# A language-model tower: another PSUM bank and order in the token stage, decode blocks moved in the ternary FFN

## The chip, the cores and the metric

The kernel runs on one core of a Trainium2 chip. Its time is the device time of one execution in microseconds (us), the median of 3 runs. Five engines work side by side, each with its own list of instructions: TensorE (PE in the profile), VectorE (DVE), ScalarE (ACT), GpSimd (POOL) and SyncE (SP), which here only issues DMA transfers. Each engine takes its instructions strictly in the order of its list; engines wait for one another on semaphores.

## The reference, cut to what matters

```python
# x: 8 sequences of 256 token ids. D = 512, so 2048 tokens x 512 features.
enc = one_hot(x, 512) + sinusoidal_pe            # token stage
for wq, wk in layers:                            # 4 layers, 512x128 weights
    sims = (enc @ wq) @ (enc @ wk).T / sqrt(128) # per sequence, causal mask
    enc = softmax(sims) @ enc
h = enc
h = h + attn(layernorm(h))      # RWKV: mix each token with the one before it,
                                # three 512 -> 2048 products, a scan over time, 2048 -> 512
h = h + ffn(layernorm(h))       # weights rounded to -1, 0, 1 times one scale, exact gelu
h = h + moba(layernorm(h))      # 16 heads, attention over the best blocks
h = h + lut_ffn(layernorm(h))   # weights are lut[index], 16 entries; silu(gate) * up
```

where the mixed inputs of the RWKV part are `xk = h * mix_k + h_shifted * (1 - mix_k)`, and the same for v and r.

## The kernel before, in words

Five stages follow one another: token stage, RWKV, FFN, MoBA attention, LUT FFN. All is written instruction by instruction. The order on each engine is the order in which the code of that engine calls its helpers; no scheduler moves anything. Products with fp32 accuracy are made of fp16 pairs: a value x is kept as a high half hi = fp16(x), made by ScalarE, and a low half lo = fp16(x - hi), made by VectorE or GpSimd, and TensorE makes three passes (hi·hi, hi·lo, lo·hi).

**Token stage.** 16 units, one for each pair (layer l, chunk c) of 4 layers and 4 chunks of 512 tokens (two sequences each). Their order is the diagonal one: (0,0), (0,1), (1,0), (0,2), (1,1), (2,0), (0,3), and so on to (3,3). A unit does, on TensorE: q and k projections (`tok_project`), scores (`pe_scores`, L251 and L253), transposes of the probabilities (`pe_transpose_probs`, L261); for l < 3 the product E·W of the chunk with the next layer's weights in two halves (`tok_ew`, b = 0 and 1, 24 matmuls each, L408); for l > 0 the product of encoding and probabilities in transposed form (`tok_pt`, L424 to L428), and for l = 1 and 2 the same product in row form, which the next layer reads (`tok_pr`, L438 to L442, here called pr); for l = 3 the output of the chunk (`tok_out`, L468). Between these stand ScalarE's and VectorE's steps: q and k as hi/lo halves (L266/L270, L274/L278), row maxima, exponentials, normalization, and hi/lo halves of every product (for pr: L1546 and L1649; for E·W: L1463 and L1569). PSUM has eight banks. E·W half 0 lies in bank 6, half 1 in bank 7; the pr product lies in banks 6 and 7 too; the scores lie in banks 2 and 3; the outputs of chunks 0 and 1 lie in 6, 7, 2, 3.

Beside this, each unit splits one of 16 pieces of RWKV weights: SP loads it to `stg` (two halves), ScalarE makes the high halves (`rw_split_act`, L1386, 2 instructions), GpSimd the low halves (`rw_split_pool`, L1393, 4 instructions), SP stores the piece to DRAM. In eight units ScalarE also sums absolute values of FFN weights (`tok_act_abs`, L1497) for the ternary scale. After the last chunk's layer, `mix_dve` and `mix_act` (L1355, L1362, L1370, L1379) make the 12 mixed inputs of the first chunk (e = 0 to 11) for RWKV: y by VectorE, hi by ScalarE, lo by VectorE. Output tiles pass through `h` (`tok_act_out`), and LayerNorm of chunk 0 runs at unit 12 (LN_UNIT).

The RWKV stage begins (L678) when its first weights, loaded from DRAM again by `load_rw(0)`, are there.

**FFN stage.** 64 steps t, 16 for each chunk (k = t mod 16): a projection (L929), gelu, and four steps later the second product (L946). Its weights come in 8 pieces over SP (`load_ff`, L1722) and are made ternary by GpSimd (L1051, L1055, L1059, 12 instructions a piece). LayerNorm statistics of the next chunk run beside it.

**Decode blocks.** 48 blocks of VectorE work (L820 to L842; about 6.6 us each) turn indices into weights for the LUT stage; each is loaded and stored by SP (L1777, L1785). 39 stand in the RWKV stage and 9 in the FFN stage, at the steps t listed in `FF_DEC`. On SP's queue the store of a block waits until the block is done, and everything behind it in that queue waits too.

## Time and profile before

| | us |
|---|---|
| median of 3 runs (lowest, highest) | 2463.64 (2461.04, 2465.51) |
| profiled execution | 2462.3 |
| its span in the trace | 2460.3 |
| TensorE busy | 2323.6 |
| VectorE busy | 1654.4 |
| ScalarE busy | 788.6 |
| GpSimd busy | 376.2 |
| token stage, to the first RWKV matmul | 283.66 |

The mean granted TensorE clock is 0.981 of full. The profiled execution stands 1.3 us under the median, and 2.0 us of it lie outside the span. TensorE is busy for 94% of the span; what a change can win lies where it is not, or where it runs at the lower clock. Busy times are sums for one engine and overlap between engines; an engine's idle time counts only if the end of the kernel depends on it. In a row of a timeline, "xN" is a run of N instructions of one kind, and the bracket at its end tells how long the engine had been idle and which instruction released it.

### The profile page before, as it was taken

To read this page: it belongs to the slowest core of one execution; us is meant where nothing else is said; L and a number is where in the kernel's file an instruction comes from. 1 tells how busy PE (TensorE), PEld (TensorE's weight loads), DVE (VectorE), ACT (ScalarE), POOL (GpSimd) and SP (SyncE) were. 2 spreads that over 40 slices of the span, in tenths; PEclk is the share of its full clock that TensorE was granted. 3 is DMA by queue.
4 is the path that set the end of the run, shared out by engine and by line. 5 is a ranking of instruction groups with operands and counts; after the bars stand their busy time and mean duration, and the time that the engine had idled before them with its cause. 6 is when DMAs were issued, how large, how long until landed. Compare 5 with 4: busy or idle time off the path is not lost.

```text
span 2460.3 us, 32611 instructions
## 1 busy us (share of the span) xinstructions
PE 2323.6 (94%) x12610; PEld 1202.9 (49%) x12610; DVE 1654.4 (67%) x3165; ACT 788.6 (32%) x1683; POOL 376.2 (15%) x416
## 2 busy tenths in 40 slices
PE   5877799999999999889999999999999997999999
PEld 3666444444444444434455555555555554444444
DVE  6577599998999787676465555555555565778623
ACT  5576412122121113333343333333333332211111
POOL 2353100000000412630040004002100300411000
PEclk9898899999999999999999999999999998999999
DMA  4554623333332440200020001001100100100001
GB/s 161 171 172 171 227 92 114 125 121 114 122 120 86 163 165 33 78 31 19 27 69 1 1 1 69 1 2 35 35 1 1 52 1 1 56 1 1 1 1 69
DMA packets 50799, 166.71 MB, mean 68 GB/s; under 512 B 4048, under 2 KB 16976, under 8 KB 41680
## 3 DMA queue, kind: packets, MB, share of 16 engines
q1 hardware_dynamic: 50640, 164.56, 18.9%
q8 instruction: 103, 1.69, 0.3%
q14 instruction: 56, 0.46, 0.1%
HBM read 137.28 MB, written 27.26 MB: 67 GB/s over the span
## 4 chain that ended last, share of the span: by engine, by line
PE 80%; DVE 12%; ACT 4%; issue 2%; POOL 1%; DMA 1%; SPq 0%; DVEq 0%; ACTq 0%
PE ps L678 19%; PE ps L239 13%; PE ps L1289 7%; PE ps L690 7%; PE ps L1114 6%; PE ps L1101 6%; PE ps L571 4%; PE ps L929 3%; PE ps L946 3%; PE ps L1135 2%; PE ps L253 2%; PE ps L408 2%; PE ps L261 2%; PE ps L251 1%; PE ps L536 1%
## 5 line engine op out<-in xcount | busy, mean ns | idle before, releaser
L678 PE MATMUL ps<-planes 128*128 128x512 f16 x1224 | 270.0, 379 | 1.4 <-DVE work L735 1.4
L678 PE MATMUL ps<-planes,wa 128*128 128x512 f16 x1080 | 239.2, 380 | 5.2 <-DMA wa<-rw 5.2
L239 PE MATMUL ps<-planes,wa 128*128 128x512 f16 x840 | 201.5, 385 | 5.1 <-DVE planes L1576 5.1
L678 PEld LDWEIGHTS ps<-planes 128*128 128x128 f16 x1224 | 119.5, 98 | 143.4 <-DVE work L735 2.3
L239 PE MATMUL ps<-planes 128*128 128x512 f16 x768 | 180.9, 379 | 1.5 <-issue 1.5
L718 ACT ACTIVATE work<-work 128x512 f16<-128x512 f32 x64 | 40.3, 630 | 442.2 <-DVE work L751 442.2
L678 PEld LDWEIGHTS ps<-planes,wa 128*128 128x128 f16 x1080 | 106.0, 98 | 131.6 <-issue 7.5
L516 POOL TENSOR_TENSOR rstd<-rstd,half 128x4 f32<-128x4 f32 x16 | 17.1, 1071 | 871.1 <-DVE rstd L511 871.1
L294 ACT ACTIVATE ps<-ps,nmax 128x128 f32<-128x128 f32 x160 | 54.5, 341 | 295.4 <-DVE nmax L288 295.3
L833 DVE COPY_PREDICATED work<-work 128x1024 f32<-128x1024 int16 x144 | 120.4, 836 | 21.6 <-DVE work L833 0.8
L946 PE MATMUL ps<-wa,work 128*128 128x512 f16 x512 | 124.6, 387 | 9.0 <-DVE h L976 9.0
L815 DVE TENSOR_SCALAR work<-work,lutx,par 128x256 int32<-128x256 int32 x384 | 132.7, 421 | 0.0
L929 PE MATMUL ps<-planes,wa 128*128 128x512 f16 x512 | 126.0, 391 | 4.0 <-POOL wa L1059 4.0
L239 PEld LDWEIGHTS ps<-planes,wa 128*128 128x128 f16 x840 | 83.2, 99 | 93.2 <-issue 5.7
L1289 PE MATMUL ps<-planes 128*128 128x512 f16 x528 | 116.9, 379 | 2.6 <-DVE work L1327 2.6
L1289 PE MATMUL ps<-planes,wa 128*128 128x512 f16 x528 | 116.6, 379 | 0.0
L239 PEld LDWEIGHTS ps<-planes 128*128 128x128 f16 x768 | 75.1, 98 | 78.7 <-issue 1.7
L318 DVE TENSOR_TENSOR work<-ps,work 128x768 f16<-128x768 f32 x76 | 72.7, 956 | 47.4 <-ACT work L314 47.4
L1219 DVE TENSOR_TENSOR h<-ps,h 128x512 f32<-128x512 f32 x64 | 44.3, 692 | 83.5 <-PE ps L1114 76.9
L966 DVE TENSOR_TENSOR work<-work 128x512 f16<-128x512 f32 x64 | 49.1, 778 | 74.4 <-ACT work L962 74.4
L899 POOL TENSOR_SCALAR planes<-stg 128x512 f16<-128x512 f32 x44 | 30.9, 728 | 437.8 <-PE ps L1114 416.5
L301 DVE RECIPROCAL rinv<-rsum 128x4 f32<-128x4 f32 x80 | 14.2, 177 | 120.0 <-ACT ps L296 120.0
(193 smaller groups left out, 4442.3 us busy)
## 6 DMA issues: line engine op xcount, KB each, us to landing
planes<-rw SPq DMA_DIRECT2D x17, 2048.0 KB, 7.9
wa<-rw SPq DMA_DIRECT2D x15, 2048.0 KB, 7.3
stg<-in_rw_w SPq DMA_DIRECT2D x32, 512.0 KB, 3.8
stg<-in_ff_w SPq DMA_DIRECT2D x16, 1024.0 KB, 5.1
rw<-wa SPq DMA_DIRECT2D x16, 1024.0 KB, 7.0
stg<-in_mo_w SPq DMA_DIRECT2D x16, 1024.0 KB, 4.8
work<-in_glu_idx SPq DMA_DIRECT2D x48, 128.0 KB, 2.1
glu_dec<-work SPq DMA_DIRECT2D x48, 128.0 KB, 1.7
```

The lines of the kernel that those rows point to most:

```text
L239: mm = te.matmul(ps[:, bank, :], w(i, kt), x(j, kt), start=(kt == 0 and n == 0), stop=(kt == KT - 1 and n == 2))
L318: ve.tensor_tensor(pT[1].rearrange("p (b k) -> p b k", b=2), pT_view, pT[0].rearrange("p (b k) -> p b k", b=2), ALU.subtract).then_inc(pT_ ...
L571: mm = te.matmul(ps[:, bank, :], x, y, start=(m == 0), stop=(m == len(pairs) - 1))
L678: mm = te.matmul(ps[:, what, :], rw_w(q, what, i, kt, m), mix[what][j][:, kt, at:at + CH], start=(kt == 0 and z == 0), stop=(kt == KT - 1 ...
L690: mm = te.matmul(ps[:, 4 + j, :], oT[t % 4][x][:, j * P:j * P + P], rw_wo(q, y, m), start=(n == 0 and z == 0), stop=(n == HEADS - 1 and z ...
L815: return ve.tensor_scalar(dec_v[:, j, :].bitcast(I32), dec_idx, lutx[:, j:j + 1], lut[:, 2 * j:2 * j + 1], ALU.bitwise_and, ALU.bitwise_xor)
L833: ins = ve.copy_predicated(pairs[:, :, 0, :], mask, pairs[:, :, 1, :])
L929: mm = te.matmul(ps[:, t % 3, :], slot[:, at:at + P], tokT[x][:, kt, c * CH:c * CH + CH], start=(kt == 0 and x == 0), stop=(kt == KT - 1 a ...
L946: mm = te.matmul(ps[:, 4 + j, :], gT[t % FF_BUF][x][:, j * P:j * P + P], slot[:, PW + m * D:PW + m * D + D], start=(k == 0 and x == 0), st ...
L1101: mm = te.matmul(ps[:, bank, :], tokT[x][:, kt, tt * P:tt * P + P], halves(slot, 2)[y][:, kt * CH:kt * CH + CH], start=(kt == 0 and z == 0 ...
L1114: mm = te.matmul(ps[:, FB, :], x, y, start=(z == 0), stop=(z == len(pairs) - 1))
L1289: mm = te.matmul(ps[:, bank, :], glu_halves(g, piece)[i][:, at:at + P], tokT[j][:, kt, c * CH:c * CH + CH], start=(kt == 0 and z == 0), st ...
```

## The change

1. E·W half 0 goes to bank 2 (the scores' bank) in every unit whose predecessor has l > 0, else it stays in bank 6 (`ew_bank`). It waits there for the previous probabilities' normalization (`probs`), and no longer for pr's low half (`pr_lo`); that wait moves to half 1. The scores (`tok_scores`, new) write bank 3 first, and bank 2 only when E·W half 0 has been read (`ew_lo`). The outputs of chunks 0 and 1 use banks 6, 7, 3, 6.
2. The order in the token stage: at the start ScalarE's queue issues the first two weight loads, the rest of the token ids is loaded earlier, and the one-hot columns are made in another order; on ScalarE the split of a RWKV piece moves from the end of a unit to behind the copy of the transposed probabilities, the absolute sums move to behind q and k, the row encodings by a step; the LayerNorm transposes of chunk 0 stand behind the scores.
3. The mixed inputs of chunk 0 are spread over the last three units. VectorE makes the y, ScalarE the hi, and GpSimd the low halves of e = 3 to 11 (nine of twelve), all in front of its last RWKV split.
4. `load_rw(0)` is issued one piece earlier, in front of the last turn of the SP loop.
5. `FF_DEC` is (15, 23, 27, 31, 39, 43, 47, 55, 59) instead of (3, 15, 17, 21, 31, 34, 38, 47, 50), and SP loads `mo_w` pieces 0 and 1 in front of the store of the second block.

```diff
+        def ew_bank(u, b):
+            return 7 if b == 1 else 6 if u == 0 or TOK[u - 1][0] == 0 else 2
...
             if b == 0:
                 pe.wait_ge(enc_lo, KT * (c + 1))
                 pe.wait_ge(w_ready, l + 2)
+                if ew_bank(u, 0) == 2:
+                    pe.wait_ge(probs, u + 1)
+            else:
                 if u > LN_UNIT:
                     pe.wait_ge(ln_done, TPC)
                 if u > 0 and nth(*TOK[u - 1], (1, 2)) > 0:
                     pe.wait_ge(pr_lo, nth(*TOK[u - 1], (1, 2)))
+                if u in OUT_AT:
+                    pe.wait_ge(to_free, TPC * OUT_AT.index(u) + 2)
             if k > 0:
                 pe.wait_ge(ew_lo, 2 * k - 1 + b)
-            if u in OUT_AT:
-                pe.wait_ge(to_free, TPC * OUT_AT.index(u) + b + 1)
...
-        TO_BANK = [(6, 7, 2, 3), (6, 7, 2, 3), (6, 7, 0, 1), (6, 7, 4, 5)]
+        TO_BANK = [(6, 7, 3, 6), (6, 7, 3, 6), (6, 7, 0, 1), (6, 7, 4, 5)]
...
-        FF_DEC = (3, 15, 17, 21, 31, 34, 38, 47, 50)
+        FF_DEC = (15, 23, 27, 31, 39, 43, 47, 55, 59)
...
+        def mix_lo_pool(pool, e):
+            pool.wait_ge(mix_hi, e + 1)
+            ge.tensor_tensor(mix_dst(e, 1), mix_out(e), mix_dst(e, 0), ALU.subtract).then_inc(mix_lo, 1)
...
-        ABS_AT = (0, 1, 2, 3, 8, 10, 11, 13)
+        ABS_AT = (0, 1, 2, 3, 4, 10, 11, 13)
...
+        def tok_scores(pe, u, ew0):
+            pe.wait_ge(q_split, u + 1)
+            pe.wait_ge(k_split, u + 1)
+            for b in range(2):
...
+                    te.matmul(ps[:, 3, b * S:b * S + S], qs[i][:, t0 + P:t0 + S], ks[j][:, t0:t0 + S], start=(n == 0), stop=(n == 2))
+            if ew0:
+                pe.wait_ge(ew_lo, ew0)
+            for b in range(2):
...
+                    mm = te.matmul(ps[:, 2, b * P:b * P + P], qs[i][:, t0:t0 + P], ks[j][:, t0:t0 + P], start=(n == 0), stop=(n == 2))
+            mm.then_inc(scored, 1)
...
             for u in range(MU):
...
+                if u == MU - 2:
+                    mix_lo_pool(pool, 3)
+                if u == MU - 1:
+                    for e in range(4, 12):
+                        mix_lo_pool(pool, e)
                 rw_split_pool(pool, u)
...
             for j in range(RW_PIECES - 1):
+                if j == RW_PIECES - 2:
+                    load_rw(0)
...
             load_ff(7)
-            store_dec(i + 1)
             for k in range(2):
                 sp.wait_ge(w_ready, WR_MO + k - 1)
                 sp.dma_start(stg[:, k, :], a["mo_w"][k]).then_inc(stg_full[k], 16)
+            store_dec(i + 1)
             store_dec(i + 2)
```

First place: TensorE in unit 3, the unit (0,2), which follows the first unit with a pr product. `ps` is PSUM, `wa` holds the weights, `planes` the encodings. Before:

```order
L408 MATMUL ps<-wa,planes 128x256 [waits pr_lo,ew_lo,w_ready,enc_lo]
L408 MATMUL ps<-wa,planes 128x256 x23
L261 MATMUL ps<-ident,work 128x128 [waits probs,pt_lo]
L261 MATMUL ps<-ident,work 128x128 x5
L251 MATMUL ps<-work 128x128 [waits k_split,q_split]
L251 MATMUL ps<-work 128x128 x2
L253 MATMUL ps<-work 128x256 x3
L251 MATMUL ps<-work 128x128 x3
L253 MATMUL ps<-work 128x256 x3
L408 MATMUL ps<-wa,planes 128x256 [waits ew_lo]
L408 MATMUL ps<-wa,planes 128x256 x23
```

and now:

```order
L415 MATMUL ps<-wa,planes 128x256 [waits probs,ew_lo,w_ready,enc_lo]
L415 MATMUL ps<-wa,planes 128x256 x23
L262 MATMUL ps<-ident,work 128x128 [waits probs,pt_lo]
L262 MATMUL ps<-ident,work 128x128 x5
L1432 MATMUL ps<-work 128x256 [waits k_split,q_split]
L1432 MATMUL ps<-work 128x256 x5
L1438 MATMUL ps<-work 128x128 [waits ew_lo]
L1438 MATMUL ps<-work 128x128 x5
L415 MATMUL ps<-wa,planes 128x256 [waits ew_lo,pr_lo]
L415 MATMUL ps<-wa,planes 128x256 x23
```

The first run of 24 matmuls no longer waits for `pr_lo` but for `probs`; `pr_lo` stands at the second run, and between the two parts of the scores there is a new wait for `ew_lo`.

Second place: ScalarE around the same unit. L1386 (L1411 in the new code) is the split of a RWKV piece, L266 and L270 (L267, L271) are q and k. Before:

```order
L1492 ACTIVATE planes<-ps 128x2x384 [waits pt_ps]
L1546 ACTIVATE planes<-ps 128x2x384 [waits pr_ps]
L1386 ACTIVATE wa<-stg 128x1024 [waits rw32_in0,rw_stored0]
L1386 ACTIVATE wa<-stg 128x1024 [waits rw32_in1]
L266 ACTIVATE work<-ps 128x512 [waits q_ps]
L270 ACTIVATE work<-ps 128x512 [waits k_ps]
L1463 ACTIVATE h<-ps 128x2x256 [waits ew_ps]
L314 ACTIVATE work<-ps 128x768 [waits pT_ps]
L1463 ACTIVATE h<-ps 128x2x256 [waits ew_ps]
L294 ACTIVATE ps,rsum<-ps,nmax 128x128 [waits row_max]
```

and now:

```order
L1534 ACTIVATE planes<-ps 128x2x384 [waits pt_ps]
L1548 ACTIVATE planes<-ps 128x2x384 [waits pr_ps]
L267 ACTIVATE work<-ps 128x512 [waits q_ps]
L271 ACTIVATE work<-ps 128x512 [waits k_ps]
L1544 ACTIVATE planes<-work 128x512 [waits row32] x3
L1505 ACTIVATE h<-ps 128x2x256 [waits ew_ps]
L315 ACTIVATE work<-ps 128x768 [waits pT_ps]
L1411 ACTIVATE wa<-stg 128x1024 [waits rw32_in0,rw_stored1]
L1411 ACTIVATE wa<-stg 128x1024 [waits rw32_in1]
L1505 ACTIVATE h<-ps 128x2x256 [waits ew_ps]
L295 ACTIVATE ps,rsum<-ps,nmax 128x128 [waits row_max]
```

The two splits stood ahead of q and k; they now stand behind the copy of the transposed probabilities (L314, L315) and ahead of the second E·W copy (L1505) and the exponentials.

Third place: the queue of SyncE in the FFN stage. L1722 (L1799) is `load_ff`, L1777 and L1785 (L1856, L1864) load the indices of a decode block and store a decoded one, L1820 (L1898) loads MoBA weights. Before:

```order
L1811 DMA planes<-in_b 128x2x256 [waits rw_out]
L1722 DMA stg<-in_ff_w 128x2048 [waits w_ready]
L1777 DMA work<-in_glu_idx 128x256 [waits dec_chain]
L1785 DMA glu_dec<-work 128x256 [waits dec_chain]
L1722 DMA stg<-in_ff_w 128x2048 [waits w_ready]
L1777 DMA work<-in_glu_idx 128x256 [waits dec_chain]
L1785 DMA glu_dec<-work 128x256 [waits dec_chain]
L1820 DMA stg<-in_mo_w 128x2048 [waits w_ready] x2
L1777 DMA work<-in_glu_idx 128x256 [waits dec_chain]
```

and now:

```order
L1890 DMA planes<-in_b 128x2x256 [waits rw_out]
L1799 DMA stg<-in_ff_w 128x2048 [waits w_ready]
L1856 DMA work<-in_glu_idx 128x256 [waits dec_chain]
L1864 DMA glu_dec<-work 128x256 [waits dec_chain]
L1799 DMA stg<-in_ff_w 128x2048 [waits w_ready]
L1898 DMA stg<-in_mo_w 128x2048 [waits w_ready] x2
L1856 DMA work<-in_glu_idx 128x256 [waits dec_chain]
L1864 DMA glu_dec<-work 128x256 [waits dec_chain]
L1856 DMA work<-in_glu_idx 128x256 [waits dec_chain]
L1864 DMA glu_dec<-work 128x256 [waits dec_chain]
```

In both, the last FFN piece (the second L1722 or L1799) stands behind the store of the first decode block of this stage; that block was at t = 3 and is now at t = 15.

## Rows read from the trace of the kernel before

**Rows 1.** Stretches: start:end length, PE PEld DVE ACT POOL busy, PEclk, DMA share, GB/s.

```profile
0.00:284.00 284.00, 207.52 (x1699) 158.16 (x1700) 185.24 (x318) 174.28 (x344) 105.28 (x93) 0.91 0.50 172
284.00:955.00 671.00, 669.54 (x3142) 309.20 (x3141) 587.42 (x1191) 142.55 (x250) 44.50 (x54) 1.00 0.34 123
955.00:1225.00 270.00, 252.47 (x1163) 116.20 (x1162) 170.22 (x319) 97.95 (x150) 75.72 (x84) 0.96 0.12 41
```

**Rows 2.** Waits of TensorE, 0 to 284 us: total, times, longest.

```profile
PE ps L251 <- DVE work L278: 13.9, 8, 2.8
PE ps L1407 <- POOL wa L1855: 13.2, 1, 13.2
PE ps L408 <- DVE planes L1649: 8.1, 4, 2.8
...
PE ps L261 <- DVE work L307: 7.6, 3, 4.7
PE ps L424 <- DVE work L318: 6.7, 2, 6.2
PE ps L678 <- DMA wa<-rw: 5.2, 1, 5.2
```

**Rows 3.** Timeline of TensorE, token stage: start, duration, instruction [idle before].

```profile
81.87 4.32 PE L408 MATMUL ps<-wa,planes 128*128 128x256 f16 x24 [2.84 <-DVE planes L1649]
...
234.47 4.80 PE L408 MATMUL ps<-wa,planes 128*128 128x256 f16 x24 [4.72 <-ACT h L1458]
...
240.76 2.78 PE L408 MATMUL ps<-wa,planes 128*128 128x256 f16 x24
249.74 0.82 PE L424 MATMUL ps<-work,planes 128*128 128x256 f16 x3 [6.20 <-DVE work L318]
...
283.66 17.05 PE L678 MATMUL ps<-planes,wa 128*128 128x512 f16 x72 [5.17 <-DMA wa<-rw]
```

**Rows 4.** Timeline of ScalarE, token stage.

```profile
80.31 2.04 ACT L1386 ACTIVATE wa<-stg 128x1024 f16<-128x1024 f32 x2
82.20 0.63 ACT L266 ACTIVATE work<-ps 128x512 f16<-128x512 f32 x1
...
245.53 1.89 ACT L1497 ACTIVATE stg<-stg 128x2048 f32<-128x2048 f32 x1
```

**Rows 5.** Groups of GpSimd by line, 0 to 284 us: busy, mean ns.

```profile
L1393 POOL TENSOR_TENSOR wa<-stg,wa 128x512 f16<-128x512 f32 x64 | 74.5, 1194 | 92.2 <-ACT wa L1386 92.2
```

**Rows 6.** Waits of TensorE, 955 to 1225 us.

```profile
PE ps L946 <- DVE h L976: 9.0, 3, 3.1
PE ps L536 <- DVE planes L525: 4.5, 1, 4.5
PE ps L929 <- POOL wa L1059: 4.0, 1, 4.0
```

**Rows 7.** Timeline of SyncE's DMA queue: store of the decode block at t = 15.

```profile
1023.41 0.33 SPq L1785 DMA_DIRECT2D glu_dec<-work  x1
```

**Rows 8.** DMA issues of the whole kernel: KB each, median us to landing.

```profile
stg<-in_ff_w SPq DMA_DIRECT2D x16, 1024.0 KB, 5.1
```

**Rows 9.** Timeline of GpSimd in the FFN stage: ternary weights of a piece.

```profile
999.89 2.69 POOL L1051 TENSOR_SCALAR stg<-stg,wsc 128x512 f32<-128x512 f32 x4
...
1005.12 2.65 POOL L1059 TENSOR_SCALAR wa<-stg 128x512 f16<-128x512 f32 x4
```

**Rows 10.** Timeline of TensorE in the FFN stage.

```profile
1017.98 1.89 PE L946 MATMUL ps<-wa,work 128*128 128x512 f16 x8
...
1055.41 1.11 PE L536 MATMUL ps<-ident,planes 128*128 128x128 f32 x4 [4.51 <-DVE planes L525]
...
1103.06 3.57 PE L946 MATMUL ps<-wa,work 128*128 128x512 f16 x8 [3.11 <-DVE h L976]
```

**Rows 11.** Timeline of VectorE in the FFN stage: L815 without and beside GpSimd.

```profile
970.57 2.67 DVE L815 TENSOR_SCALAR work<-work,lutx,par 128x256 int32<-128x256 int32 x8
...
1042.41 7.29 DVE L815 TENSOR_SCALAR work<-work,lutx,par 128x256 int32<-128x256 int32 x8
```

More of the change, by code:

```diff
@@ L1410, in tok_pe @@
                         mm.then_inc(done, 1)
[L1411 to L1415 removed]
+            tok_scores(pe, 0, 0)
+            tok_ew(pe, 0, 0)
+            tok_project(pe, 1)
+            pe_transpose_probs(pe, 0)
+            tok_ew(pe, 0, 1)
+            tok_scores(pe, 1, 0)
+            for u in range(1, MU - 2):
+                l, c = TOK[u]
                 tok_project(pe, u + 1)
@@ L1628, in tok_dve @@
+            dve_q(dve, 1)
+            dve_k(dve, 1)
+            cols_dve(dve, COLS_AT[0])
+            tok_dve_ew(dve, 0, 1)
+            dve_max(dve, 1)
+            cols_lo(dve, COLS_AT[0])
+            dve_norm(dve, 1)
+            for u in range(1, MU - 2):
+                l, c = TOK[u]
                 dve_q(dve, u + 1)
                 dve_k(dve, u + 1)
-                if u == MU - 3:
-                    mix_dve(dve, 0, 1)
-                    mix_dve(dve, 0, 2)
-                if 0 < u and l < LAYERS - 1:
+                cols_dve(dve, COLS_AT.get(u, ()))
+                if l < LAYERS - 1:
@@ L1671, in tok_dve @@
             ve.reciprocal(wsc[:, 4:6], wsc[:, 2:4]).then_inc(scale_done, 1)
+            mix_y_dve(dve, 7)
             tok_dve_pt(dve, u)
-            mix_dve(dve, 0, 3)
+            mix_y_dve(dve, 8)
+            mix_diff(dve, 0, 3)
+            for e in range(9, 12):
+                mix_y_dve(dve, e)
         def steps8(eng, pairs, own, nxt):
@@ L1771, in load_rw @@
                 sp.dma_start(dst, src).then_inc(rw_in[RW_SLOT[q]], 16)
-            load_rw(0), load_rw(1)
+            for j in range(RW_PIECES - 1):
+                if j == RW_PIECES - 2:
+                    load_rw(0)
+                if j in ABS_AT[:-1]:
+                    sp.wait_ge(abs_done, ABS_AT.index(j) + 1)
+                    load_abs(ABS_AT.index(j) + 1)
+                sp.wait_ge(rw_lo, 2 * j + 1)
+                load_rw32(j + 1, 0)
+                sp.wait_ge(rw_lo, 2 * j + 2)
+                load_rw32(j + 1, 1)
+                store_rw(j)
+            load_rw(1)
             store_rw(RW_PIECES - 1)
```

259 lines of the change are left out of this document (142 added, 117 removed).

## The prediction, made before the changed kernel ran

> **What bounds the kernel now.** I read the table of stretches first, with the ends of the stages as cuts [rows 1]. TensorE is the engine that bounds every stage, but not equally well used. In the RWKV stage it is busy for 669.54 of 671 us: whatever is taken from another engine there gives nothing. In the token stage it is busy for 207.52 of 284 us, at a granted clock of 0.91, and in the FFN stage for 252.47 of 270 us at 0.96. The change touches these two stages only, so its whole worth is in 76 us and 18 us of idle TensorE, and in the slower clock there. The second view is what TensorE waits for. In the token stage the waits are many and small [rows 2]: 13.9 us in 8 waits for the low half of k (L278), 8.1 us in 4 for pr's low half (L1649), 7.6 us for the normalization (L307), 6.7 us for L318, 13.2 us once at the start, 5.2 us once at the end for the first RWKV weights. The third view is TensorE's timeline [rows 3], which shows what a wait costs besides itself. The 24 matmuls of E·W half 0 take 4.32 us after an idle time of 2.84 us and 4.80 us after 4.72 us, and the 24 of half 1 take 2.78 us with no idle time before them. The first are run at the lower of the two clock levels (1.2 GHz) for most of their length, the last at 2.4 GHz. So a wait that goes takes 1.5 to 2.0 us more with it.
>
> **Part 1, the bank of E·W half 0.** The wait for pr's low half goes: 4 waits, 8.1 us [rows 2]. With the wait of 81.87 goes 4.32 - 2.78 = 1.54 us of slow clock [rows 3]; two of the four are long enough for that, 3.2 us. In its place the matmuls wait for `probs`, the normalization, which VectorE does ahead of the copies of pt and pr, so it comes some 2.6 us earlier. At unit 13 the wait of 4.72 us for the output copy (L1463 in the row's releaser) goes from half 0 to half 1, and 4.80 - 2.78 = 2.0 us of slow clock with it [rows 3]: 6.7 us. The new wait for `ew_lo` inside the scores stands in front of the half in bank 2; the copy and its low half are ScalarE and VectorE work of some 1.2 us, and behind E·W half 0 TensorE has the transposes and the bank-3 scores, 1.3 us: hidden, or a few tenths a unit. Sum -18.0.
>
> **Part 2, the order on ScalarE.** The split is 2.04 us for 2 instructions and q starts right behind it, at 82.20 [rows 4]. It goes behind the copy of pT, ahead of the second E·W copy and the exponential. Of the 13.9 us on L278 [rows 2], I put 8.4 us in four waits on this split, and 5 us of slow clock behind them. It doesn't all come back: the split still takes its 2 us, now ahead of the exponential, so the transposes wait instead (5 us), and the rows and columns that moved a unit come to 3 us. Net -5.4. Bounds: nothing (all comes back) and -13.4 (nothing does). The abs (1.89 us, [rows 4]) moves behind q and k in every unit; it is behind the split already, and I charge nothing more.
>
> **Part 3, the mixed inputs.** Before, VectorE and ScalarE made e = 3 to 8 in one piece in unit 13, and then ScalarE's split and abs stood ahead of the E·W copy: L424 at 249.74 waits 6.20 us, and the products behind it run at the lower clock, some 2.5 us by my count [rows 3]. Spread over three units this is gone; a wait of about 2.2 us for the transposes stays. Net -6.5. At the end, the wait for RWKV weights of 5.17 us goes, because their load is issued early [rows 3]. But GpSimd has nine low halves ahead of its last split, at 1.19 us each [rows 5] that is 10.7 us, and the last of them comes after the last y and hi. By my count it ends at 249.6 and the last output at 248.4, so the stage now ends on GpSimd. I take -3.9 of the 5.17 us (bounds 0 and -5.2).
>
> **Start.** Weight loads on ScalarE's queue bring the first matmul from 13.2 [rows 2] to about 9.8. But unit 0 and 1 then wait for one another's columns, splits and abs in ScalarE's list; I walked the first units by their durations and found the scores of unit 3 at 71.2, where they stand at 70.6 now. Nothing gained, nothing lost.
>
> The Trainium skill says that DMAs issued from the queues of SyncE, ScalarE and GpSimd run on the same 16 DMA engines and that several queues save only issue time ("Trainium Kernel Development and Optimization", section on key constraints). By this rule the two loads would gain no more than the time in which SyncE issued the four transfers ahead of them, and no transfer would be faster. The trace of before, with one queue, can't show it.
>
> The walk gives -18.0 - 5.4 - 6.5 - 3.9 = -33.8 us for the token stage, with the later start of scores by unit: -2.4 in unit 4, -12.9 in unit 7, -19.7 in units 10 to 12, -30 in unit 15. It leaves out the handoffs between engines and collisions on a port, so I take **-30**. In the RWKV stage the first decode block hangs on a fixed chain of the last split, its store and the load of indices, which now ends a little later against the first matmul: +1, an estimate without a row of its own (bounds 0 and 4).
>
> **Part 4, the decode blocks in the FFN stage.** (i) With the block at t = 3 gone, LayerNorm's statistics are 5.4 us earlier and the wait for the ternary weights goes: 4.0 us [rows 6], and 1.6 us of slow clock. -5.6. (ii) A new wait. The load of the last FFN piece stands in SyncE's queue behind the store of the first block, which was at t = 3 and is now at t = 15. The store of the block at t = 15 is issued at 1023.41 now [rows 7]. Behind it the load lands 5.1 us later [rows 8], and GpSimd makes the 12 ternary instructions, from 999.89 to 1005.12 + 2.65 = 7.9 us in the undisturbed case [rows 9]: 1036.8. TensorE wants this piece at 1017.98 [rows 10]. A wait of 18.9 us, and slow clock behind it, 3.57 - 1.89 = 1.7 us for the first eight matmuls [rows 10] and a little more: +20.9. MoBA's pieces come behind it, but aren't wanted before the next stage. (iii) The waits of L946, 9.0 us in 3, and of L536, 4.5 us [rows 6], come from blocks that fell between a gelu and its use or ahead of LayerNorm's statistics; at k = 7, 11, 15 they don't. With four slow restarts at about 2 us [rows 10] that is 21.7 us, of which 2.7 may return beside GpSimd's work, where eight L815 take 7.29 us instead of 2.67 [rows 11]. -19. Sum -5.6 + 20.9 - 19 = **-4** (bounds -10 to +6: the wait is sure in place, its size hangs on when the block ends).
>
> **The sum.** 2462.3 - 30 + 1 - 4 = 2429.3 for a profiled execution. It stands 1.3 us under the median of the runs, so 2430 (2430.6, rounded).
>
> **Rivals.** (A) Only half of the token stage's gain. For it: the waits on L278 are the largest item [rows 2] and the split they stand behind is only moved; if all of it comes back behind the exponential (8 us) and the bank wait turns into one on `probs` or `ew_lo` (another 8), the sum is 2430 + 16 = 2446. Against it: VectorE is idle for 99 of 284 us [rows 1] and `probs` is earlier by its list. (B) The wait of (ii) isn't there or is short, because VectorE reaches the block at t = 15 while TensorE is still far from the piece, or because the piece was needed later than I read: 2430 - 20 = 2410. Against it: 1017.98 and 1023.41 are both rows of the trace. (C) GpSimd and VectorE stand in each other's way at the end of the token stage. Eight L815 took 4.6 us longer beside GpSimd [rows 11]; if each of the nine low halves is held up by, or holds up, a VectorE instruction by two thirds of its own 1.19 us [rows 5], the stage ends 7 us later: 2437. The Trainium skill ("SBUF — State Buffer", section on the two sides of SBUF) gives a lock by which this would come: a VectorE instruction with two SBUF inputs and a GpSimd instruction that reads SBUF exclude each other for their whole length, and y, hi, lo are of these kinds. The L815 rows agree that the two do disturb each other. (D) The slower side: ScalarE's order. Split and abs, 2.04 + 1.89 = 3.9 us [rows 4], stand ahead of the second E·W copy and the exponential in every unit with abs, and the split in all. Should the exponential then be the last to come in each of 12 units, by 3.9 us a unit, the stage loses 12 x 3.9 = 47 us and gains 34: 2462.3 + 13 - 4 + 1 = 2472 and slower. It decides from 2.9 us a unit on (35 / 12). For it: units 1 and 2 of my walk have the exponential late by this. Against it: ScalarE is idle for 110 of 284 us [rows 1], and from unit 4 on the copy of pT stands ahead by more than the split takes.
>
> **Chances.** The forecast has 0.60, with a range of its own of 2419 to 2440. (A) 0.18, (B) 0.08, (C) 0.08, (D) 0.04, and 0.02 for a mixture of (A) and a larger wait in (ii) that ends even. What a measurement of this kernel can tell from no change is about 0.2%, 5 us. So faster 0.94, same 0.02, slower 0.04. The range goes from 2416 to 2448: it takes in (A) and (C) and the unknowns of the sum, and leaves out (B), (D), the mixture and some of the tail on either side of (A), under 0.2.
>
> **What the profile of the changed kernel should show.** The first RWKV matmul at about 254 instead of 283.66, released by GpSimd's low half of a mixed input or by the last output. No wait of TensorE for pr's low half at E·W half 0; waits on the low half of k near 5 us instead of 13.9. The L424 wait of 6.20 us gone. In the FFN stage: one wait of about 19 us for ternary weights where L946 begins its fourth group of weights, none of 4.0 us for the third L929 group, and L946 waits for L976 near nothing. RWKV, MoBA and LUT stages as long as before to 2 us. The prediction is wrong in its mechanism if the token stage doesn't end between 245 and 270 us, or if that 19 us wait is missing.

## The result, and the profile after

The changed kernel takes 2451.97 us (median of 6 runs, 2450.25 to 2454.91), the one before 2463.54 us in the same sets: a ratio of 0.9954 with a 95% interval of 0.9942 to 0.9966, so 11.6 us faster. The prediction was 2430 us with a range of 2416 to 2448. The sign was right; the gain was a third of the predicted one and the time lies outside the range. The profiled execution took 2452.19 us, its span is 2450.1 us.

By stages, from the timelines of TensorE (first matmul of each stage):

| | before | after | change | predicted |
|---|---|---|---|---|
| token stage, to the first RWKV matmul | 283.66 | 273.81 | -9.85 | -30 |
| RWKV stage, to the first FFN projection | 671.57 | 671.44 | -0.1 | +1 |
| FFN stage, to the first MoBA projection | 255.99 | 255.62 | -0.4 | -4 |
| the rest of the span | 1249.1 | 1249.2 | +0.1 | 0 |

The same stretches as in [rows 1], ten us earlier (start:end, length, busy time of PE, PEld, DVE, ACT and POOL, granted clock, DMA share, GB/s):

```profile
0.00:274.00 274.00, 204.94 (x1699) 156.90 (x1700) 191.39 (x304) 173.16 (x340) 115.78 (x99) 0.91 0.52 182
274.00:945.00 671.00, 671.00 (x3142) 309.62 (x3141) 586.78 (x1195) 144.63 (x255) 48.59 (x58) 1.00 0.34 121
945.00:1215.00 270.00, 245.83 (x1165) 115.12 (x1164) 168.09 (x319) 97.66 (x150) 69.15 (x84) 0.96 0.12 41
```

In the token stage VectorE is busy for 6 us more than before with fewer instructions, and GpSimd for 10.5 us more, in the main by the nine low halves (11.7 us). TensorE's waits there, beside [rows 2]:

```profile
PE ps L1432 <- DVE work L279: 13.7, 9, 6.2
PE ps L1447 <- DVE planes L1647: 10.9, 1, 10.9
PE ps L445 <- DVE h L1628: 8.8, 2, 6.7
PE ps L240 <- DVE planes L1647: 7.2, 2, 6.4
PE ps L262 <- DVE work L308: 6.3, 3, 2.7
PE ps L262 <- DVE planes L1670: 4.6, 2, 2.5
...
PE ps L687 <- POOL planes L1386: 3.3, 1, 3.3
...
PE ps L415 <- DVE work L308: 1.7, 2, 1.1
```

The wait of E·W half 0 for pr's low half (8.1 us) is gone, and 1.7 us on the normalization stand in its place. But the waits for k's low half are 13.7 us where they were 13.9, where the prediction had about 5, and others are new or longer: pr for E·W's low half (L445, 8.8 us), the transposes for pt's low half (L1670, 4.6 us where it was 0.8).

A cause is visible on VectorE. These are two of its groups with two inputs from SBUF, and one group (L1670) with one input from PSUM (line, instruction, count, busy us, mean ns of one, idle before):

```profile
L1647 DVE TENSOR_TENSOR planes<-work,planes 128x512 f16<-128x512 f32 x16 | 17.2, 1101 | 0.1
L1655 DVE SCALAR_TENSOR_TENSOR work<-work 128x512 f32<-128x512 f32 x16 | 16.9, 1112 | 0.0
L1670 DVE TENSOR_TENSOR planes<-ps,planes 128x768 f16<-128x768 f32 x12 | 11.4, 949 | 1.6 <-ACT planes L1534 1.6
```

Before the change the same work stood as:

```profile
L1576 DVE TENSOR_TENSOR planes<-work,planes 128x512 f16<-128x512 f32 x16 | 12.5, 804 | 4.4 <-ACT planes L1469 4.2
L1597 DVE SCALAR_TENSOR_TENSOR work<-work 128x512 f32<-128x512 f32 x16 | 11.1, 745 | 0.0
L1612 DVE TENSOR_TENSOR planes<-ps,planes 128x768 f16<-128x768 f32 x12 | 11.5, 955 | 5.0 <-ACT planes L1492 5.0
```

The low halves of the one-hot columns and the row encodings got 37% and 49% longer; the instruction that reads PSUM did not. One place shows how this reaches TensorE (timelines of GpSimd, VectorE and TensorE in the unit before scores 8):

```profile
131.60 4.95 POOL L1418 TENSOR_TENSOR wa<-stg,wa 128x512 f16<-128x512 f32 x4 [2.80 <-ACT wa L1411]
```

```profile
133.89 4.77 DVE L1655 SCALAR_TENSOR_TENSOR work<-work 128x512 f32<-128x512 f32 x3
...
139.13 0.68 DVE L308 TENSOR_TENSOR work<-ps,rinv 128x512 f32<-128x512 f32 x1
```

```profile
139.95 1.52 PE L262 MATMUL ps<-ident,work 128*128 128x128 f32 x6 [2.74 <-DVE work L308]
```

GpSimd splits a RWKV piece from 131.6 to 136.55. In that time VectorE comes to three row encodings, which take 4.77 us. In the kernel before, three of them with none of the split beside them took 2.07 us:

```profile
123.54 2.07 DVE L1597 SCALAR_TENSOR_TENSOR work<-work 128x512 f32<-128x512 f32 x3
```

The normalization behind them is 2.7 us late, and TensorE waits 2.74 us for it and then runs six transposes in 1.52 us instead of 0.82, at the lower clock. The Trainium skill states a lock of this kind ("SBUF — State Buffer", section on the two sides of SBUF): a VectorE instruction with two SBUF inputs and a GpSimd instruction that reads SBUF shut each other out of a shared port pair. The trace agrees: two-input groups are lengthened, the group that reads PSUM is not.

### The profile page after: what moved, and what is told of

It reads as the page before. It is cut to its first block, busy times and chain, and to the rows that moved or that the text cites. A ratio compares the mean times of both kernels' runs of the same rounds, so it can differ in the third digit from the quotient of the medians.

```text
span 2450.1 us, 32626 instructions
## 1 busy us (share of the span) xinstructions
PE 2315.4 (95%) x12610; PEld 1200.9 (49%) x12610; DVE 1657.3 (68%) x3156; ACT 789.3 (32%) x1683; POOL 384.5 (16%) x425
## 4 chain that ended last, share of the span: by engine, by line
PE 82%; DVE 11%; ACT 3%; issue 1%; DMA 1%; POOL 1%; SPq 0%; DVEq 0%; ACTq 0%; POOLq 0%
PE ps L687 20%; PE ps L240 13%; PE ps L1298 7%; PE ps L699 7%; PE ps L1123 6%; PE ps L1110 6%; PE ps L955 4%; PE ps L938 4%; PE ps L580 4%; PE ps L1144 2%; PE ps L262 2%; PE ps L254 2%; PE ps L415 1%; PE ps L545 1%; PE ps L1147 1%
## 5 line engine op out<-in xcount | busy, mean ns | idle before, releaser
L525 POOL TENSOR_TENSOR rstd<-rstd,half 128x4 f32<-128x4 f32 x16 | 17.5, 1095 | 845.5 <-DVE rstd L520 845.5
L955 PE MATMUL ps<-wa,work 128*128 128x512 f16 x512 | 123.6, 386 | 23.9 <-POOL wa L1068 18.4
```

What stands on the lines that cost most here:

```text
L955: mm = te.matmul(ps[:, 4 + j, :], gT[t % FF_BUF][x][:, j * P:j * P + P], slot[:, PW + m * D:PW + m * D + D], start=(k == 0 and x == 0), st ...
```

## The experiments

Each run is the named kernel with the edit shown. All times are medians beside the kernel before on the same chip (2462.5 to 2464.3 us in the sets); differences to the changed kernel are against its 2451.97 us. "First RWKV" is the start of the first RWKV matmul, 273.81 us in the changed kernel and 283.66 us before. I call theory 1 that GpSimd's reads collide with VectorE, since the split has been moved beside two-input instructions; theory 2 that ScalarE's new order eats the gain.

**The FFN stage alone, on the kernel before.**

```diff
-        FF_DEC = (3, 15, 17, 21, 31, 34, 38, 47, 50)
+        FF_DEC = (15, 23, 27, 31, 39, 43, 47, 55, 59)
...
-            store_dec(i + 1)
             for k in range(2):
...
+            store_dec(i + 1)
```

> The kernel before with the change in the FFN stage alone (the new FF_DEC and the MoBA loads ahead of the second block's store). In the trace of the changed kernel the FFN stage lasts 255.6 us from its first L938 to the first L240 of the next stage against 256.0 before, so the account by stages expects 2463 (-0.4 us, within 2), with a wait of about 18 us of the second product for ternary weights and one of 5.5 us for VectorE. My prediction's -4 would be 2459. If the two stages do not simply add, because the blocks' place depends on when the stage begins, it would be off by over 2 us from 2463.

Measured 2464.63 us, ratio 1.0002 (0.9992 to 1.0012). The account by stages holds: the FFN part of the change, with the wait that it brings, is worth nothing.

**The last FFN piece's load ahead of the block's store.**

```diff
-            store_dec(i)
             sp.wait_ge(w_ready, WR_FF + 6)
             load_ff(7)
...
                 sp.dma_start(stg[:, k, :], a["mo_w"][k]).then_inc(stg_full[k], 16)
+            store_dec(i)
             store_dec(i + 1)
```

> The changed kernel with the load of the last FFN piece, and the first two MoBA loads, put ahead of the store of the first decode block of the FFN stage in SyncE's queue. If the 18.4 us wait comes from that store alone, as predicted: it vanishes with 1.5 us of slow clock behind it, 2452 - 20 = 2432 (range 2429 to 2436). Rival: GpSimd's ternary and MoBA work, now earlier, falls beside VectorE's decode blocks and LayerNorm and gives a part back: 2436 to 2445.

Measured 2430.14 us, ratio 0.9862 (0.984 to 0.9885): 21.8 us under the changed kernel. The wait vanishes and nothing of its size takes its place; the FFN stage lasts 237.1 us instead of 255.6. TensorE's waits in the FFN stage of the changed kernel, and then of this one:

```profile
PE ps L955 <- POOL wa L1068: 18.4, 1, 18.4
PE ps L955 <- DVE h L985: 5.5, 1, 5.5
```

```profile
PE ps L955 <- DVE h L985: 5.5, 1, 5.5
PE ps L545 <- DVE planes L1222: 1.2, 1, 1.2
```

**GpSimd's split later in the unit.**

```diff
+                if 0 < u < MU - 3:
+                    pool.wait_ge(probs, u + 2)
                 rw_split_pool(pool, u)
```

> The changed kernel in which GpSimd starts the split of a RWKV piece in units 1 to 12 only when the next unit's normalization is done. In the trace of the changed kernel VectorE's instructions with two inputs from SBUF are longer when they stand beside GpSimd's split: three row encodings take 4.77 us at 133.89 where three took 2.2 before; the group's mean is 1.11 us against 0.75. Theory 1 (this collision eats the missing gain of the token stage): these groups fall back to near 0.75 us, and the first RWKV matmul comes at 262 to 268 instead of 273.8, 2440 to 2446. Theory 2 (ScalarE's order, the split ahead of the second E.W copy and the exponential): nothing changes on the path, 2451 to 2455, since ScalarE's list is the same; the chain of loads may cost some us.

Measured 2465.2 us, 13 us slower than the changed kernel, first RWKV at 284.79. VectorE's rows fell to 0.744 us and its columns to 0.79 us, as theory 1 has it, but the pieces' chain (split, next load, split) now holds ScalarE, whose split stands ahead of E·W's copy and the exponential. ScalarE's waits, and TensorE's behind them:

```profile
ACT wa L1411 <- DMA stg<-in_rw_w: 32.4, 13, 6.7
```

```profile
PE ps L445 <- DVE h L1628: 14.6, 4, 6.9
```

So it decides nothing between the theories: it takes one cost away and brings another in.

**GpSimd's split without its reads** (this leaves the low halves of the RWKV weights out; zeros stand in their place).

```diff
-                    ins = ge.tensor_tensor(wa[:, at + PW + x:at + PW + x + CH], stg[:, 0, x:x + CH], wa[:, at + x:at + x + CH], ALU.subtract)
+                    ins = ge.memset(wa[:, at + PW + x:at + PW + x + CH], 0.0)
```

> The changed kernel in which GpSimd writes zeros in place of the low halves of the RWKV weights: it leaves the low halves out, reads nothing from SBUF there, and is as many instructions. Theory 1 (collision): VectorE's two-input instructions fall to 0.75 us wherever they stood beside the split, and the first RWKV matmul comes at 258 to 265, 2436 to 2444. Theory 2 (ScalarE's order): 2450 to 2453, the first RWKV matmul at 271 or later.

Measured 2429.97 us: 22 us less, first RWKV at 250.16, more than theory 1 had. But a write takes 525 ns where a subtraction takes 1245, so the split is also shorter. Hence the same with the time kept:

```diff
+                    for y in range(x, x + CH, 64):
+                        ins = ge.memset(wa[:, at + PW + y:at + PW + y + 64], 0.0)
```

> As the kernel with zeros in place of the RWKV weights' low halves (which it leaves out too), but written in pieces of 64 columns, so that GpSimd is busy about as long as with the real subtraction (8 writes of some 0.15 us for each 1.2 us subtraction) and still reads nothing. It parts what e4 gained by the missing reads from what it gained by a shorter GpSimd chain. Collision: VectorE's two-input instructions near 0.75 us, first RWKV matmul at 250 to 256, 2430 to 2436. Shorter chain (load, split, next load): first RWKV matmul at 266 to 274, 2446 to 2452.

Measured 2430.21 us, the same again, first RWKV at 251.85. GpSimd's writes (8 for one subtraction, 153 ns each, 1.22 us), and VectorE's groups beside them:

```profile
L1419 POOL MEMSET wa<- 128x64 f16 x486 | 43.3, 153 | 84.6 <-ACT wa L1411 84.6
```

```profile
L1648 DVE TENSOR_TENSOR planes<-work,planes 128x512 f16<-128x512 f32 x16 | 12.3, 791 | 0.1
L1656 DVE SCALAR_TENSOR_TENSOR work<-work 128x512 f32<-128x512 f32 x16 | 11.0, 745 | 0.0
```

A GpSimd split that is as long but reads nothing leaves these groups at their short times. The reads are what costs 22 us, not the length of the chain.

**Control: the kernel before with the same write-only split** (low halves left out as above).

> The control: the kernel before with GpSimd writing zeros in pieces of 64 columns in place of the RWKV weights' low halves (which it leaves out). If the 22 us that the reads cost in the changed kernel come from where the change put the split, the kernel before loses little by its reads: its groups stand at 0.75 to 0.89 us already, 2456 to 2462. If the reads cost as much in both, and the change only did not get rid of them: 2440 to 2448.

Measured 2460.27 us, ratio 0.9989 (0.9978 to 1.0001). In its trace the token stage is 7.2 us shorter (first RWKV at 276.48), but the FFN stage is 5.2 us longer; the wait of 4.5 us on L525 [rows 6] is 7.6 us there, and why was not tried. So, by one trace of each kernel, the reads cost 7 us of the token stage before the change and 22.0 us after it: 15 us came in with the change.

**The split back at the end of a unit.**

```diff
-                else:
-                    rw_split_act(act, u)
                 if l < LAYERS - 1:
                     tok_act_ew(act, u, 1)
...
-                if u == LN_UNIT:
-                    rw_split_act(act, u)
+                rw_split_act(act, u)
```

> The changed kernel with ScalarE's split of a RWKV piece back at the end of a unit, behind the copies of pt and pr. GpSimd's split then runs beside VectorE's work on PSUM (low halves of pt, pr, q, k), as before the change. Theory 1 (collision with VectorE's two-input instructions): the row encodings' mean falls from 1.11 to about 0.75 us, the waits behind the split for q and k come back (8 us and slow clock), net earlier: first RWKV matmul at 260 to 270, 2438 to 2448. Theory 2 (moving the split is a gain, something else eats it): later than 273.8 by about 5 us, 2455 to 2460.

Measured 2443.25 us, 8.7 us faster than the changed kernel, first RWKV at 264.10. Rows and columns on VectorE:

```profile
L1644 DVE TENSOR_TENSOR planes<-work,planes 128x512 f16<-128x512 f32 x16 | 12.3, 792 | 0.1
...
L1652 DVE SCALAR_TENSOR_TENSOR work<-work 128x512 f32<-128x512 f32 x16 | 11.0, 745 | 0.0
```

TensorE's waits for k's low half rise from 13.7 to 20.3 us, as they must with the split ahead of q and k, and still the stage is shorter. And the same place without the reads (the eight small writes again):

> The write-only kernel (the same part left out) with ScalarE's split back at the end of a unit. With the real subtraction that place is 8.7 us faster than the middle (2443.2 against 2452.0). If it is faster only because GpSimd's reads then fall beside VectorE's work on PSUM, the order turns round without the reads, and the middle is the better place by my prediction's 5.4 us and more: 2435 to 2442. If the place at the end is better for ScalarE's own order: 2420 to 2428.

Measured 2432.06 us against 2430.21 with the split in the middle: neither of the two expected ranges. Without the reads the two places are the same to 2 us, about what these runs can tell; with them the middle is 9 us worse.

What the reads cost, in the medians and in the token stage of one trace each:

| | with reads | without | cost in the token stage |
|---|---|---|---|
| kernel before | 2462.46 | 2460.27 | 7.2 |
| changed, split in the middle | 2451.97 | 2430.21 | 22.0 |
| changed, split at the end | 2443.25 | 2432.06 | 9.9 |

So the place beside rows and columns costs 11 to 12 us of the 22. The other 10 or 11 stay with the split at the end, though rows and columns are clean there. In that trace other instructions with two SBUF inputs are longer than in the one without the reads: the one-hot columns (L1636, L1637 in the other) 1026 against 861 ns, the mixed inputs' y (L1377) 1066 against 929, VectorE's three low halves of them (L1382) 1003 against 689. From scores 13 to scores 15, where the mixed inputs stand, it needs 36.6 us against 30.4.

**The bank, asked three times.** Half 0 in bank 6, with its old waits and the old banks of the outputs:

```diff
-        def ew_bank(u, b):
-            return 7 if b == 1 else 6 if u == 0 or TOK[u - 1][0] == 0 else 2
+        def ew_bank(u, b):
+            return 6 + b
```

> The changed kernel with E.W half 0 always in bank 6, its waits for pr's low half and the output copies back at half 0, and the outputs of chunks 0 and 1 in banks 6, 7, 2, 3. My prediction's term for the bank is 18 us: 2470 if it is whole. By the traces it is partly hidden now, since the normalization on which half 0 waits instead comes late itself, in units with row encodings: 2458 to 2466.

> E.W half 0 in bank 6 with its old waits, and the split on ScalarE back at the end of a unit. Beside the kernel with only the split moved back (2443.2) it asks again what the bank is worth, now without the collision. If the collision hid the bank's gain of 18 us (it is 2.9 us with the split in the middle): 2453 to 2461. If the bank is worth little whatever GpSimd does, because the next step of TensorE waits for the same units of ScalarE and VectorE work: 2445 to 2449.

> The write-only kernel (low halves of the RWKV weights left out, zeros written in their time, so no reads of SBUF by that step) with E.W half 0 in bank 6 and its old waits. It asks what the bank is worth where GpSimd collides with nobody and the split stands in the middle of a unit. If my prediction's term of 18 us is right and only the collision hid it: 2430 + 18 = 2448. If the bank is worth little because TensorE then waits for q and k instead: 2431 to 2436.

| | bank 2 | bank 6 | the bank's worth |
|---|---|---|---|
| as changed | 2451.97 | 2454.86 | 2.9 |
| split at the end of a unit | 2443.25 | 2443.54 | 0.3 |
| split in the middle, no reads | 2430.21 | 2434.29 | 4.1 |

The first two came out below both of their expected ranges, the third in the lower one. The collision did not hide the bank's 18 us: they were never there. In the token stage alone bank 6 is not even behind in the first two: first RWKV at 272.78 against 273.81 and 263.53 against 264.10; in the third it is, 255.16 against 251.85. Up to that matmul TensorE is idle for 72.1, 66.6 and 59.1 us with bank 6 and for 69.1, 63.5 and 55.3 with bank 2, so the new bank takes 3 to 4 us of waiting away. But with bank 2 it is busy for longer with the same matmuls, by 4.0, 3.6 and 0.5 us. With bank 6 the waits for pr's low half are back, 5.9, 4.9 and 5.0 us in 4. In one of the units:

```profile
81.19 2.78 PE L412 MATMUL ps<-wa,planes 128*128 128x256 f16 x24 [0.33 <-DVE planes L1667]
```

This is E·W half 0 with bank 6 and the split at the end; the wait of 2.84 us of [rows 3] is 0.33 us without any change of bank, so in this unit the rest of the new order had taken it away already.

**GpSimd's LayerNorm step behind the split.**

```diff
-                if u == OUT_AT[0]:
+                if u == OUT_AT[0] + 1:
                     ln_pool_chunk(pool, 0, 0)
```

> The changed kernel with GpSimd's LayerNorm step of chunk 0 one unit later in its list, so behind the split of piece 10. In the trace of the changed kernel GpSimd stands idle for 21.9 us until 195.16 on VectorE's variance for that step, the pieces' loads come late by it, and ScalarE waits 6.6 and 3.3 us for them ahead of the second E.W copy in unit 12 (202.16, 206.52), behind which TensorE waits 6.7 us (208.84). If this is a cost of its own: first RWKV matmul 3 to 5 us earlier, 2447 to 2449. If the time is taken back by the tail, where GpSimd ends last: 2451 to 2453.

Measured 2444.91 us: 7.1 us faster, first RWKV at 266.77, more than expected. In the changed kernel, GpSimd, then ScalarE, then TensorE:

```profile
195.16 1.02 POOL L525 TENSOR_TENSOR rstd<-rstd,half 128x4 f32<-128x4 f32 x1 [21.90 <-DVE rstd L520]
196.15 4.49 POOL L1418 TENSOR_TENSOR wa<-stg,wa 128x512 f16<-128x512 f32 x4
```

```profile
202.16 1.06 ACT L1411 ACTIVATE wa<-stg 128x1024 f16<-128x1024 f32 x1 [6.56 <-DMA stg<-in_rw_w]
206.52 1.06 ACT L1411 ACTIVATE wa<-stg 128x1024 f16<-128x1024 f32 x1 [3.30 <-DMA stg<-in_rw_w]
```

```profile
208.84 0.82 PE L445 MATMUL ps<-planes,work 128*128 128x256 f16 x3 [6.67 <-DVE h L1628]
```

With the step behind the split, GpSimd splits piece 10 at 184.49 and ScalarE waits for a load once, by 0.5 us.

This is most of what the middle place loses. With the step moved the middle stands at 2444.91, the end at 2443.25: 1.7 us apart instead of 8.7. The step costs without the reads too; in the write-only kernel with the split in the middle ScalarE waits as well:

```profile
185.28 1.06 ACT L1411 ACTIVATE wa<-stg 128x1024 f16<-128x1024 f32 x1 [5.62 <-DMA stg<-in_rw_w]
189.50 1.06 ACT L1411 ACTIVATE wa<-stg 128x1024 f16<-128x1024 f32 x1 [3.16 <-DMA stg<-in_rw_w]
```

There the interval from scores 12 to 13 is 18.4 us, with the split at the end 12.9. So the 1.9 us by which the middle is better without the reads is a gain of some 7.4 us (an estimate: 1.9 + 5.5) less 5.5 us for this step. A kernel without the reads and with the step moved was not run.

**The nine low halves on VectorE.** `mix_lo_pool` for e = 3 to 11 replaced by `mix_lo_dve`, each behind its high half.

> The changed kernel with the nine low halves of e = 3 to 11 made by VectorE, each behind its high half, instead of GpSimd. It takes 9 x 0.69 = 6.2 us more of VectorE, and takes nine GpSimd reads of SBUF off: VectorE's mix instructions (L1377, L1367) fall from 1.13 and 1.31 us toward 0.75 and 0.69, some 6 us less. If GpSimd in the tail costs (3.3 us of TensorE's wait before the first RWKV matmul and the lengthened y): 1 to 4 us earlier, 2448 to 2451. If VectorE is the longer chain in the tail: the same or up to 4 us later, 2452 to 2456.

Measured 2449.53 us, 2.4 us faster (first RWKV at 272.10), in the first range, but hardly clear of the scatter (2446.6 to 2451.24). The move to GpSimd gains nothing.

**Versions to beat both kernels.**

First, the edits of the last piece's load and of GpSimd's LayerNorm step together.

> The changed kernel with the two edits that paid by themselves, the last FFN piece's load ahead of the decode block's store (-21.8 us) and GpSimd's LayerNorm step behind the split (-7.1 us). They lie in different stages: 2452 - 28.9 = 2423 (2421 to 2425).

Measured 2424.34 us, ratio 0.9839 (0.9822 to 0.9857): the two edits add.

On top of these two edits, with the split at the end for units 1 to 8 and in the middle from unit 9, and two low halves on VectorE:

```diff
-                else:
+                elif u > 8:
                     rw_split_act(act, u)
...
-                if u == LN_UNIT:
+                if u == LN_UNIT or u < 9:
                     rw_split_act(act, u)
...
-                    for e in range(4, 12):
+                    for e in range(4, 10):
                         mix_lo_pool(pool, e)
...
+            mix_lo_dve(dve, 10)
+            mix_lo_dve(dve, 11)
```

> The two paying edits of e10, the split at the end of a unit for units 1 to 8 (those with columns and rows on VectorE) and in the middle from unit 9 on, and the low halves of e = 10 and 11 on VectorE. By the intervals between scores in the traces (units 0 to 9 as with the old split, the rest as with the LayerNorm step behind): first RWKV matmul at about 257, so 2452 - 21.8 - 17 = 2413 (2409 to 2418). If the loads of pieces at the step from one place to the other hold ScalarE: up to 2421.

Measured 2424.37 us, beyond even the upper rival's 2421. Where the split's place changes, ScalarE waits for loads (161.54, 1.39 us; 166.00, 3.40 us), and the interval from scores 10 to 11 is 21.6 us instead of 15.1.

The same with the split at the end of every unit, as in its own experiment above:

> A version to beat 2424.3: the split at the end of every unit, the last FFN piece's load ahead of the decode block's store, GpSimd's LayerNorm step behind the split, low halves of e = 10 and 11 by VectorE. 2443.2 - 21.8 = 2421.5, and 1 us less for the tail: 2418 to 2423. The mixed version at 2424.4 lost 6 us where the split's place changes between units 8 and 9, in waits of ScalarE for the pieces' loads; this one has no such step.

Measured 2423.2 us, ratio 0.9835 (0.9819 to 0.9852). It is 0.2 us above its range and the fastest with all of the work, level with the two at 2424.3 within what the runs can tell. First RWKV is at 264.06, with only the split at the end it was at 264.10: there the LayerNorm step costs nothing that shows.

The same with the split further forward, and out of its place at the end of a unit (but for LN_UNIT):

```diff
                 rows_act(act, ROWS_AT.get(u - 1, ()))
+                if u != LN_UNIT:
+                    rw_split_act(act, u)
                 if u in ABS_AT:
```

> As e15, but with the split behind q, k and the row encodings and ahead of the first E.W copy. GpSimd's split then begins some 3 us earlier in a unit than in the changed kernel and should be done when VectorE comes to its rows (133.9 us in unit 7), and q and k don't wait for it. If the collision is what costs, this has the gain of both places: L1655's mean near 0.75 us, first RWKV matmul at 252 to 260, 2408 to 2417. If the pieces' loads hold ScalarE's list (a piece needs about 11 us from split to the next one's landing, in units of 12 to 15 us): 2420 to 2430.

Measured 2431.86 us, with first RWKV at 272.98, 9 us behind the last. VectorE's rows and columns are clean (0.744 and 0.790 us), but ScalarE stands for loads of pieces early in the stage:

```profile
53.35 1.06 ACT L1411 ACTIVATE wa<-stg 128x1024 f16<-128x1024 f32 x1 [3.92 <-DMA stg<-in_rw_w]
57.04 1.06 ACT L1411 ACTIVATE wa<-stg 128x1024 f16<-128x1024 f32 x1 [2.64 <-DMA stg<-in_rw_w]
```

TensorE's waits behind it:

```profile
PE ps L240 <- DVE planes L1647: 12.2, 2, 11.4
...
PE ps L1438 <- DVE h L1628: 10.7, 6, 3.9
```

With the split ahead of the copy of E·W half 0 and of the columns, these two waits come ahead of both. The copy starts at 59.90 instead of 53.51 in the kernel before this one, TensorE waits 11.4 us for the columns instead of 4.6, and the scores of unit 3 come at 77.29 instead of 70.84: 6.5 of the 9 us. This is the second expectation's mechanism, 2 us above its range. The waits on L1438, 10.7 us where they were 4.6, are for the low half of E·W half 0, which the scores in bank 2 need. Here ScalarE's order and the pieces' loads are the cost, not rows and columns.

## Why the prediction was wrong

The time is 22 us above the forecast, and 20 of them lie in the token stage. By the prediction's own sign its mechanism was wrong: that stage ends at 273.81, outside the 245 to 270 us that it named. Against its walk, the start of the scores, measured from the kernel before:

| | predicted | changed kernel | without GpSimd's reads |
|---|---|---|---|
| unit 4 | -2.4 | +2.6 | -4.6 |
| unit 7 | -12.9 | -5.5 | -15.3 |
| unit 12 | -19.7 | -6.2 | -22.2 |
| unit 15 | -30 | -9.1 | -31.0 |

**The FFN stage: right in its main step.** The wait behind `load_ff` was predicted at 18.9 us and is 18.4 us (the terms as written, 1023.41 + 5.1 + 7.9, give 1036.4 and so 18.4, not 1036.8 and 18.9); the one of 4.0 us and the one of 4.5 [rows 6] are gone. Of the 9.0 us on L976 one wait stays, in a new place, where near nothing was predicted: 5.5 us on L985 (the same line in the new code) at 1099.20, behind a decode block that ran beside GpSimd's MoBA split (timelines of VectorE and GpSimd):

```profile
1084.91 6.04 DVE L824 TENSOR_SCALAR work<-work,lutx,par 128x256 int32<-128x256 int32 x6
```

```profile
1086.16 4.64 POOL L912 TENSOR_TENSOR planes<-stg,planes 128x512 f16<-128x512 f32 x4
```

Together -0.4 us instead of -4, inside the bounds I gave. The price of such a block, 4.6 us, stood in [rows 11], and I charged 2.7 us for it.

**Part 1, the bank, is the first step that failed:** 18.0 us predicted, 0.3 to 4.1 us measured. I added up waits that went, 12.8 us, each with its slow clock, as if TensorE's list were the chain that bounds a unit. Of the waiting 3 to 4 us went, and TensorE took up to 4 us longer over its matmuls, where I had 5.2 us less. My reading is that a unit is bound by its loop through all three engines (scores, maximum, exponential, normalization, transposes), so that TensorE, waiting less at E·W, waits more elsewhere; in the kernel without the reads its waits for k's low half are 15.1 us with bank 2 and 12.0 with bank 6, but in the other two pairs they are no shorter with bank 6, so this is not shown. The part of the 18 us in unit 13, 6.7 us, belongs to the other parts of the new order: with bank 6 and the split at the end the wait of 4.72 us is gone too. (The row names L1458, the output copy, as its releaser, not L1463, as the prediction has it; the meaning is the same.)

**Part 2, the moved split, is the second:** -5.4 us predicted, +8.7 us measured with the reads, -1.9 us without. What I priced was the time on ScalarE's list, and by the estimate of 7.4 us above that price may have been about right. Two things behind it were put at nothing. The first is GpSimd's split, which follows ScalarE's: it moved from beside VectorE's work on PSUM to beside its rows and columns, and the move costs 10.6 us with the reads more than without. I had named the collision as rival (C), with a sign of it in [rows 11], but only for the nine low halves at the end, at 7 us; the other allowance for handoffs and collisions was 3.8 us. All of GpSimd's split reads together cost 22 us of the token stage, 15 more than before. The lists that I read show each engine by itself; I never asked what GpSimd's split would stand beside.

The second is GpSimd's LayerNorm step, unchanged in the text, which stood ahead of its split of piece 10 before as well. With ScalarE's split the last of a unit it costs nothing that shows. Moved ahead of the E·W copy, that split hands every delay of a load on: 7.1 us.

**Part 3, the mixed inputs:** from scores 12 to 15 I had 10.3 us less than before; it is 2.9 us less, with the split at the end 6.4, and with bank 6 as well 10.0. The stage ends on GpSimd's last low half, as predicted, but 3.3 us behind the outputs, where I had 1.2.

**The start** gained nothing, as predicted: the first matmul is at 10.9 us where I had 9.8, and the scores of unit 3 at 73.7, with bank 6 and the split at the end 71.6, where I had 71.2.

**What the rest of the order is worth** was too small in the prediction. The kernel with bank 6 and the split at the end, so with neither of the first two parts, is 20 us faster to the first RWKV matmul than the kernel before; the terms for what it has, part 3 and the 6.7 us in unit 13, come to 17. The scores of unit 3 come 1 us later in it than before, 12 us are won from there to unit 13, 10 us in units 13 and 14, and the tail is 1 us longer. So it gains 12 us in units 3 to 12, where the prediction charged the sums and the start with nothing and the moved rows and columns as a cost of 3. How this divides over the order of rows, columns and sums was not tried by edits of their own.

The sum: my walk ended at 249.9 us (283.66 - 33.8) with all durations taken from the kernel before, where the reads cost 7 us of the stage, and the kernel without the reads measures 251.85. That the two are so near is in part luck: the walk had some 14 us for the bank that are not there, and left out most of what the rest of the order gains and the 5.5 us of the LayerNorm step. Its total is nearly met by the kernel without the collision; its split into terms is not.

## What to carry to other kernels

When a step on one engine moves, ask what the step that follows it on another engine will run beside: here a free reordering on ScalarE shifted GpSimd's reads onto VectorE's two-input instructions and made ScalarE pass on the delay of a load, and the two cost more than it could gain. A wait that goes need not shorten the stage by its length; test it by putting the wait back in the new kernel. A store that waits for late work, in front of a load in the same queue, costs the load its lead, and one line moved was worth 21.8 us.

## What the runs showed of the hardware

- Four GpSimd subtractions that read SBUF made three two-input VectorE instructions take 4.77 us instead of 2.07; GpSimd instructions of the same total length that only write left the group at 745 ns each. VectorE instructions with one input from PSUM stayed at 949 to 955 ns in the changed kernel, in the one before and with the split at the end.
- The loss is not only VectorE's: the four subtractions took 4.95 us at 131.60 and 4.49 us at 196.15, where VectorE had only instructions with at most one SBUF input beside them.
- A GpSimd write of 64 columns of fp16 took 153 ns, one of 512 columns 525 ns.
